# Two further columns for the linear layer's first matmul in every slot

## Chip, cores and metric

The kernel runs on one core of a Trainium2 chip. The metric is the time on the device in microseconds, from the first to the last instruction of the core and what lies around them; it is given as the median of several runs. One execution was taken with the hardware profiler; the rows further down come from it.

## What is computed

Thirty-two graphs of 256 nodes with 384 features each go through two layers of a graph network, and then through a residual sum and a layer norm. Cut to what matters:

```python
B, S, H, L = 32, 256, 384, 2
h = x
for l in range(L):
    m_left  = einsum('bsh,oh->bso', h, W_left[l])
    m_right = einsum('bsh,oh->bso', h, W_right[l])
    u_left  = einsum('bih,bjh->bij', h, m_left) / sqrt(H)
    u_right = einsum('bih,bjh->bij', h, m_right) / sqrt(H)
    u = u_left * upper_or_diagonal(adj) + u_right * transpose(strict_upper(adj))
    e = exp(u) * adj
    attention = e / (sum(e, axis=2) + 1e-10)
    h_lin = einsum('bsh,oh->bso', h, W_lin[l]) + b_lin[l]
    ctx = attention @ h_lin
    h = relu(layer_norm(ctx, ln_a[l], ln_b[l]))     # std with ddof=1, eps 1e-3
out = layernorm(x + h)
```

## The kernel before

One **slot** is one layer of one graph. Four graphs form a quad and run through eight **phases**: phases 0 to 3 are layer 0 of the four, phases 4 to 7 layer 1. Eight quads make 64 slots. A slot's `half` is its phase modulo 2: even phases use the first of two buffers `ht` for the transposed activations, odd phases the second. There is no scheduler: each engine runs a hand-written list of steps for each slot, and semaphores order the engines among each other.

Every product is made of three passes over fp32r numbers that are split into a high and a low part (high by high, low by high, high by low), so each product of a 128-row block with a depth of 384 is nine matmuls. TensorE's list for slot s is:

- `project(s, 0..2)` (line 453): the activations times W_right and W_left, 54 matmuls of 256 columns. Here the activations `ht` stream through and the weights `wr`, `wl` are held. The very first of the slot is widened by `FURTHER = 2` columns, to 258.
- `context` of the slot before (line 508): 12 matmuls of 384 or 386 columns.
- `linear(s, 0)` and `linear(s, 1)` (line 467): the first 256 of the 384 output columns of the linear layer, 18 matmuls, with `ht` held and the weights `wt` streaming. Only the first matmul of `linear(s, 0)` is widened, by `FURTHER_LIN`.
- `scores(s, 0)` and `scores(s, 1)`: for each half of the rows, nine matmuls for the last 128 columns of the linear layer together with one block of scores (line 482), and nine for the other two blocks of scores (line 488); all of 256 columns.

That is 54 + 12 + 18 + 36 = 120 matmuls a slot. In slots 1 to 3 of the first quad three transposes (line 417) stand between `linear(s, 0)` and `linear(s, 1)` in addition.

VectorE's work around this: line 811 adds the bias to the linear layer, line 820 masks the scores, lines 829 and 833 weigh the exponentials, line 844 measures the context. `project(s, 0)` may start once VectorE has masked the first half of the scores of the slot before and has added its first bias, because it writes the same banks of PSUM. ScalarE makes the exponentials and the high parts of most operands, GpSimd low parts and masks, and the sync engine issues the DMAs.

The tables for the opening widths, and the line that uses the second one:

```python
FURTHER = 2
FURTHER_LIN = ((0, 2), (4, 6))      # [layer][half]
wide = S + FURTHER_LIN[s.layer][s.half] if i == 0 and k == 0 and a == b else S
```

So the first matmul of the linear layer has 256 columns in phases 0 and 2, 258 in phases 1 and 3, 260 in phases 4 and 6, and 262 in phases 5 and 7. The columns beyond 256 are weights that follow in memory; their products land in the part of the bank that `scores` writes from new later in the slot.

Of the kernel before, what the change touches and what calls it, by code (L numbers as in the profile page):

```python
# [66 lines left out]
def build(nc, x, adj, w_left, w_right, w_lin, b_lin, ln_a, ln_b, out):  # L67
    B, S, H = x.shape
# [11 lines left out]
    QUARTERS = P // TILE  # L80
    LINE = 64
    FURTHER = 2
    FURTHER_LIN = ((0, 2), (4, 6))
    ROW = L * H + 2 * S
    DDOF = (H / (H - 1.0)) ** 0.5

    with ExitStack() as ctx:
# [322 lines left out]
        def _(pe):  # L410
# [47 lines left out]
            def linear(s, i):  # L458


                pe.wait_ge(g_lo_ready, s.done(NH, i + 1))
                if i == 0 and s.first_quad and s.stream == 0:
                    pe.wait_ge(wt_lo_ready, NH * (s.layer + 1))
                for k in range(NH):
                    for a, b in PASSES:
                        wide = S + FURTHER_LIN[s.layer][s.half] if i == 0 and k == 0 and a == b else S
                        nc.tensor.matmul(proj[i][:, 0:wide], ht[a][:, s.half, k, i * P:(i + 1) * P],  # L467
                                         wt[b][:, s.layer, k, 0:wide],
                                         start=(k == 0 and a == b), stop=(k == NH - 1 and b == "lo"))
# [48 lines left out]
            def slot(s):  # L518
                prev = s.shift(-1)
                project(s, 0)  # L520
                project(s, 1)
                if is_first(s):
                    transpose_lin(0, range(NH))
                project(s, 2)
                if not is_first(s):
                    context(prev)
                linear(s, 0)
                if s.first_quad and 1 <= s.phase <= NH:
                    transpose_lin(1, (s.phase - 1,))
                linear(s, 1)  # L530
                scores(s, 0)
                scores(s, 1)
# [589 lines left out]
```

## Time and profile before

| | us |
|---|---|
| median of 3 runs | 955.63 (955.35 to 956.04) |
| the profiled execution, its own time | 955.61 |
| its span, first to last instruction | 953.9 |
| TensorE busy | 939.6 |
| VectorE busy | 784.8 |
| ScalarE busy | 554.7 |
| GpSimd busy | 407.4 |

The span is what the rows cover; 1.7 us of the execution's time lie outside it. Matmuls are pipelined: one of 256 columns takes some 280 ns from its start to its end, but the next starts long before that end. What a matmul costs in a full row of them is the distance from one start to the next, and that is best read from the length of a stretch divided by the number of matmuls that start in it. (The counts in brackets in such rows also hold neighbours that reach into the stretch.)

### The profile page before, as it was taken

To read this page: it belongs to the slowest core of one execution; us is meant where nothing else is said; L and a number is where in the kernel's file an instruction comes from. 1 tells how busy PE (TensorE), PEld (TensorE's weight loads), DVE (VectorE), ACT (ScalarE), POOL (GpSimd) and SP (SyncE) were. 2 spreads that over 40 slices of the span, in tenths; PEclk is the share of its full clock that TensorE was granted. 3 is DMA by queue.
4 is the path that set the end of the run, shared out by engine and by line. 5 is a ranking of instruction groups with operands and counts; after the bars stand their busy time and mean duration, and the time that the engine had idled before them with its cause. 6 is when DMAs were issued, how large, how long until landed. Compare 5 with 4: busy or idle time off the path is not lost.

```text
span 953.9 us, 21285 instructions
## 1 busy us (share of the span) xinstructions
PE 939.6 (99%) x7739; PEld 938.4 (98%) x7739; DVE 784.8 (82%) x1750; ACT 554.7 (58%) x1217; POOL 407.4 (43%) x422
## 2 busy tenths in 40 slices
PE   9999999999999999999999999999999999999994
PEld 8999999999999999999999999999999999999994
DVE  6887988778987889878897788877898778887787
ACT  4665655655656656556556565555555555565565
POOL 2323564235632356324563246532555315553252
PEclk9999999999999999999999999999999999999998
DMA  8753244334352333514244251533416333352201
GB/s 178 193 116 74 65 97 123 66 74 87 75 145 45 77 85 81 147 51 78 68 107 121 61 93 43 145 84 72 90 41 154 85 72 73 61 145 78 46 8 60
DMA packets 305464, 85.01 MB, mean 89 GB/s; under 512 B 268240, under 2 KB 305360, under 8 KB 305360
## 3 DMA queue, kind: packets, MB, share of 16 engines
q1 hardware_dynamic: 304016, 82.87, 38.6%
q8 instruction: 61, 1.00, 0.4%
q10 hardware_dynamic: 1344, 0.79, 0.3%
q14 instruction: 43, 0.35, 0.1%
HBM read 58.46 MB, written 25.17 MB: 88 GB/s over the span
## 4 chain that ended last, share of the span: by engine, by line
PE 97%; DVE 1%; issue 1%; DMA 0%; ACT 0%; POOL 0%; POOLq 0%; DVEq 0%; ACTq 0%
PE both L453 28%; PE proj L453 14%; PE both L467 14%; PE ctx_ps L508 14%; PE both L488 14%; PE both L482 14%; DMA w_stage<-in_L_gnn_W_right 0%; PE ctx_ps L515 0%; DVE stats L844 0%; DVE zy L855 0%; PE spare L417 0%; POOL out_inv L1024 0%; POOL zy L1048 0%; DVE masked L820 0%; DVE hl_lo L838 0%
## 5 line engine op out<-in xcount | busy, mean ns | idle before, releaser
L1020 POOL TENSOR_TENSOR std<-moments,half 128x2 f32<-128x2 f32 x64 | 82.7, 1292 | 233.4 <-DVE moments L849 233.4
L1029 POOL TENSOR_TENSOR hl_lo<-hl_full,hl_hi 128x384 fp32r<-128x384 f32 x126 | 131.2, 1051 | 104.6 <-ACT hl_hi L615 104.6
L620 ACT ACTIVATE expd<-masked 128x256 f32<-128x256 f32 x128 | 53.6, 419 | 94.0 <-DVE masked L824 94.0
L467 PE MATMUL both<-wt_g_hi,ht_hi 128*128 128x256 f32 (+3 forms) x384 | 107.5, 280 | 0.0
L467 PE MATMUL both<-wt_g_hi,ht_lo 128*128 128x256 f32 x384 | 107.4, 280 | 0.0
L488 PE MATMUL both<-wt_g_lo,ht_hi 128*128 128x256 f32 x384 | 107.3, 280 | 0.0
L467 PE MATMUL both<-wt_g_lo,ht_hi 128*128 128x256 f32 x384 | 107.3, 279 | 0.0
L482 PE MATMUL both<-wt_g_hi,ht_hi 128*128 128x256 f32 x384 | 107.2, 279 | 0.0
L482 PE MATMUL both<-wt_g_lo,ht_hi 128*128 128x256 f32 x384 | 107.2, 279 | 0.0
L488 PE MATMUL both<-wt_g_hi,ht_hi 128*128 128x256 f32 x384 | 107.2, 279 | 0.0
L488 PE MATMUL both<-wt_g_hi,ht_lo 128*128 128x256 f32 x384 | 107.1, 279 | 0.0
L482 PE MATMUL both<-wt_g_hi,ht_lo 128*128 128x256 f32 x384 | 107.1, 279 | 0.0
L453 PE MATMUL both<-ht_hi,wr_hi 128*128 128x256 f32 (+1 forms) x384 | 106.9, 279 | 0.2 <-ACT ht_hi L581 0.2
L453 PE MATMUL both<-ht_hi,wr_lo 128*128 128x256 f32 x384 | 106.6, 278 | 0.0
L453 PE MATMUL both<-ht_lo,wr_hi 128*128 128x256 f32 x384 | 106.6, 278 | 0.0
L453 PE MATMUL both<-ht_hi,wl_lo 128*128 128x256 f32 x384 | 106.4, 278 | 0.0
L453 PE MATMUL both<-ht_hi,wl_hi 128*128 128x256 f32 x384 | 106.4, 278 | 0.0
L453 PE MATMUL both<-ht_lo,wl_hi 128*128 128x256 f32 x384 | 106.3, 278 | 0.0
L820 DVE TENSOR_TENSOR masked<-both,mask 128x384 f32<-128x384 f32 x128 | 71.0, 554 | 29.5 <-PE both L488 28.5
L829 DVE TENSOR_TENSOR expd<-expd,adj_t 128x256 f32<-128x256 f32 x128 | 88.0, 716 | 2.4 <-ACT expd L620 0.8
L641 ACT ACTIVATE zy<-zy,inv_std 128x384 f32<-128x384 f32 x62 | 34.9, 610 | 93.9 <-DVE zy L855 91.5
L610 ACT CAST wt_g_hi<-both 128x512 fp32r<-128x512 f32 x128 | 71.9, 580 | 28.0 <-PE both L453 27.6
(130 smaller groups left out, 3364.5 us busy)
## 6 DMA issues: line engine op xcount, KB each, us to landing
x_res<-in_x SPq DMA_DIRECT2D x32, 384.0 KB, 4.0
z_rows<-zy SPq DMA_DIRECT2D x32, 384.0 KB, 2.5
tiles<-z_rows SPq DMA_DIRECT2D x128, 96.0 KB, 3.0
tiles<-in_x SPq DMA_DIRECT2D x124, 96.0 KB, 3.2
out<-zy SPq DMA_DIRECT2D x31, 384.0 KB, 3.3
adj_tiles<-in_adj SPq DMA_DIRECT2D x128, 64.0 KB, 2.5
adj_stage<-in_adj SPq DMA_DIRECT2D x32, 256.0 KB, 3.4
w_stage<-in_L_gnn_W_lin SPq DMA_DIRECT2D x2, 576.0 KB, 6.3
```

The lines of the kernel that those rows point to most:

```text
L453: last = nc.tensor.matmul(proj[c][:, at:at + wide], w[a][:, s.layer, k, c, :], turned(ht[b], s)[:, k * S:k * S + wide], start=(step == 0), ...
L467: nc.tensor.matmul(proj[i][:, 0:wide], ht[a][:, s.half, k, i * P:(i + 1) * P], wt[b][:, s.layer, k, 0:wide], start=(k == 0 and a == b), st ...
L482: last = nc.tensor.matmul(proj[j][:, S:2 * S].rearrange("p (n r) -> p n r", n=2), ht[a][:, s.half, k, j * P:(j + 1) * P], third_columns(s, ...
L488: last = nc.tensor.matmul(score[j], ht[a][:, s.half, k, j * P:(j + 1) * P], g[b][:, k, (j + 1) * P:(j + 3) * P], start=(k == 0 and a == b) ...
L508: last = nc.tensor.matmul(ctx_ps[:, i, 0:wide], pt[a][:, j, i * P:(i + 1) * P], hl[b][:, j, 0:wide], start=(j == 0 and a == b), stop=(j == ...
L610: nc.scalar.copy(g["hi"][:, c, :], proj[c][:, :]).then_inc(g_hi_ready, 1)
L620: nc.scalar.activation(expd[:, j, :], masked[:, j, j * P:j * P + S], ACT.Exp, scale=1.0 / TEMPER).then_inc(exp_ready, 1)
L641: nc.scalar.activation(yi, yi, ACT.Identity, scale=inv_std[:, i:i + 1]).then_inc(scaled_ready, 1)
L820: nc.vector.tensor_tensor(masked[:, j, :], score_row[j], mask[:, s.stream, j, :], ALU.mult).then_inc(masked_ready, 1)
L829: nc.vector.tensor_tensor(expd[:, j], expd[:, j], adj_t[:, s.stream, j], ALU.mult).then_inc(weighed_ready, 1)
L1020: nc.gpsimd.tensor_tensor(std[:, :], moments[:, :, 1], half[:, :], ALU.pow).then_inc(std_ready, 1)
L1029: nc.gpsimd.tensor_tensor(hl["lo"][:, i, 0:H], hl_full[:, i, :], hl["hi"][:, i, 0:H].bitcast(F32), ALU.subtract).then_inc(hl_lo_ready, 1)
```

## The change

The table of four numbers becomes one number, and the line that used the table uses it:

```diff
-    FURTHER_LIN = ((0, 2), (4, 6))
+    FURTHER_LIN = 2
```

```diff
-                        wide = S + FURTHER_LIN[s.layer][s.half] if i == 0 and k == 0 and a == b else S
+                        wide = S + FURTHER_LIN if i == 0 and k == 0 and a == b else S
```

The first matmul of the linear layer has 258 columns in every slot. It stays as it is in phases 1 and 3, gains two columns in phases 0 and 2, loses two in phases 4 and 6 and four in phases 5 and 7. Every engine has the same instructions in the same order as before; 48 matmuls differ in their width alone.

## Rows read from the trace of the kernel before

**Rows 1.** The page: span, TensorE's busy time, and its granted clock by slice.

```profile
span 953.9 us, 21285 instructions
...
PE 939.6 (99%) x7739; PEld 938.4 (98%) x7739; DVE 784.8 (82%) x1750; ACT 554.7 (58%) x1217; POOL 407.4 (43%) x422
...
PEclk9999999999999999999999999999999999999998
```

**Rows 2.** Waits of TensorE: who waited for whom; us in total, times, longest.

```profile
PE ctx_ps L515 <- ACT pt_hi L627: 1.6, 1, 1.6
```

**Rows 3.** Stretches, phases 0, 1, 4, 5: length, PE busy (matmuls), clock, DMA.

```profile
364.03:378.61 14.58, 14.58 (x122) 1.00 0.55 118
378.61:392.96 14.35, 14.35 (x121) 1.00 0.69 175
...
421.90:436.73 14.83, 14.83 (x122) 1.00 0.40 78
436.73:451.09 14.36, 14.36 (x122) 1.00 0.33 60
```

**Rows 4.** Linear, scores, next project: phases 0, 1, 4; then the context behind phase 4.

```profile
364.03:366.15 2.12, 2.12 (x20) 1.00 0.29 47
366.15:370.39 4.24, 4.24 (x38) 1.00 0.79 173
370.39:376.53 6.14, 6.14 (x57) 1.00 0.66 145
378.61:380.67 2.06, 2.06 (x20) 1.00 0.25 40
380.67:384.75 4.08, 4.08 (x39) 1.00 0.80 203
...
384.75:390.88 6.13, 6.13 (x56) 1.00 0.80 197
...
421.90:424.02 2.12, 2.12 (x20) 1.00 0.04 8
424.02:428.26 4.24, 4.24 (x38) 1.00 0.23 88
428.26:434.63 6.37, 6.37 (x57) 1.00 0.48 77
434.63:436.73 2.10, 2.10 (x15) 1.00 0.83 131
```

**Rows 5.** Groups of line 467 by form: columns, count, busy us, mean ns, idle.

```profile
L467 PE MATMUL both<-wt_g_hi,ht_hi 128*128 128x256 f32 x336 | 94.0, 280 | 0.0
...
L467 PE MATMUL both<-wt_g_hi,ht_hi 128*128 128x262 f32 x16 | 4.5, 283 | 0.0
L467 PE MATMUL both<-wt_g_hi,ht_hi 128*128 128x260 f32 x16 | 4.5, 281 | 0.0
L467 PE MATMUL both<-wt_g_hi,ht_hi 128*128 128x258 f32 x16 | 4.5, 281 | 0.0
```

**Rows 6.** Stretches in the first quad's phase 2: first nine matmuls, then the scores.

```profile
43.52:44.59 1.07, 1.07 (x11) 1.00 0.90 299
45.95:50.04 4.09, 4.09 (x39) 1.00 0.37 73
```

**Rows 7.** Stretches of whole quads, and the last quad without its last slot.

```profile
131.52:247.78 116.26, 116.26 (x962) 1.00 0.39 87
...
829.04:930.94 101.90, 101.90 (x842) 1.00 0.30 74
```

**Rows 8.** Timeline: masked scores of phases 7 and 0, project behind: start, us, instruction, wait.

```profile
472.27 0.56 DVE L820 TENSOR_TENSOR masked<-both,mask 128x384 f32<-128x384 f32 x1 [0.39 <-PE both L488]
...
485.17 0.55 DVE L820 TENSOR_TENSOR masked<-both,mask 128x384 f32<-128x384 f32 x1
...
486.64 0.28 PE L453 MATMUL both<-ht_hi,wr_hi 128*128 128x258 f32 x1
...
486.85 0.56 DVE L820 TENSOR_TENSOR masked<-both,mask 128x384 f32<-128x384 f32 x1 [0.22 <-PE both L488]
```

## The prediction, before the result was known

> **What bounds the kernel now.** I read the page first. TensorE is busy for 939.6 of 953.9 us, and its granted clock is at the upper level (2.4 GHz) in every slice but the last [rows 1]. Then its list of waits: four entries, 3.4 us in all, all ahead of the first slot or behind the last; the longest is the 1.6 us at the end [rows 2]. So no other engine holds TensorE back inside the 64 slots, and the time can only come from how fast TensorE's own row of matmuls runs.
>
> The third view is the busy time by stretch, one stretch a slot (from the first matmul of a slot's linear layer to that of the next). Every slot issues the same 120 matmuls of nearly the same widths, yet they do not take the same time [rows 3]: phases 0 and 2 take 14.58 us, phases 1 and 3 take 14.35, phases 4 and 6 take 14.83, phases 5 and 7 take 14.36 (one row stands for each pair). The only number in the code that follows this pattern is the one that the change edits: the further columns are 0, 2, 4 and 6 there.
>
> Cutting slots into their parts shows where it lies [rows 4]. The scores are 36 matmuls of 256 columns: 4.24 us in phases 0 and 4, that is 117.8 ns from one start to the next, but 4.08 us in phase 1, or 113.3 ns. These instructions are alike and their clock is 1.00 in both. So TensorE runs in one of two cadences, about 4.4 ns apart, and keeps its cadence for dozens of matmuls. What switches it is a matmul of another width. In phase 0 the linear layer opens with 256 columns and runs slowly (2.12 us for 18), the scores stay slow, and the next slot's project, which opens with 258, is fast: 6.14 us for 54 matmuls, 113.7 ns each. In phase 4 the linear layer opens with 260 and is slow, the scores are slow, and project stays slow despite its 258 (6.37 us, 118.0 ns each). With 258 in phase 1 linear and scores are fast. The opening matmul itself is no dearer: 280 ns for 256 columns, 281, 281 and 283 for 258, 260 and 262 [rows 5].
>
> **The change, part by part.** In 48 of the 64 slots one matmul changes its width: 256 to 258 in phases 0 and 2, 260 to 258 in phases 4 and 6, 262 to 258 in phases 5 and 7. Nothing is added, removed or moved, on any engine or queue. The two columns that it writes beyond the first 256 are written anew by the scores, and what waits ahead of the linear layer covers them already, so there is no new wait. The columns' own price is nothing that counts: 280 against 281 ns [rows 5]; at 1 ns for each of 16 slots it is under 0.02 us.
>
> What counts is the cadence that 258 leaves behind, and here I choose by the nearest row. Every linear layer is entered out of a context of the slot before, and that takes 2.08 us where project was fast (phase 1's 14.35 less its parts of 2.06, 4.08 and 6.13) [rows 3, 4]. From such an entry 258 gave the fast cadence in every phase 1 and 3. So I take 14.35 us, phase 1's row, for all phases. Phases 0 and 2 give 0.23 us each, phases 4 and 6 0.48 us each (their project is then entered from fast scores, as it is behind phase 1), phases 5 and 7 0.01 us each: 2 x 0.23 + 2 x 0.48 + 2 x 0.01 = 1.44 us a quad.
>
> Is it the columns, or is it that phases 0, 2, 4 and 6 use the first of the two activation buffers? The first quad answers that in part [rows 6]. In its phase 2 three transposes of 128 columns stand in the middle of the linear layer; the nine matmuls before them took 1.07 us (118.9 ns each, slow), and the scores behind them 4.09 us (113.6 ns, fast), out of the same first buffer. So that buffer can run fast, and an odd instruction is enough to bring it there.
>
> The sum. The six quads from 131.52 to 829.04 us each take as long as the first of them, 116.26 us, to 0.01 [rows 7]; they give 6 x 1.44 = 8.64. The last quad has seven full slots, 101.90 us [rows 7], and gives 1.43; its last slot 0.01. In the first quad phase 0 gives 0.23, phases 4 to 7 together 0.98, and phase 2 only what its first nine matmuls lose, 9 x (118.9 - 113.3) ns = 0.05; phases 1 and 3 have their 258 already. That is 1.26. Together 8.64 + 1.43 + 0.01 + 1.26 = 11.34 us. The profiled execution took 955.61 us (953.9 of span and 1.7 around it), 0.02 us from the median of the runs, 955.63. So the forecast is 955.6 - 11.3 = **944.3 us**.
>
> Who is late next? VectorE. At the tightest place, project of the slot behind phase 0, its masked scores end at 485.17 + 0.55 = 485.72, and project starts at 486.64, 0.92 us later [rows 8]. With fast matmuls project would start 0.23 us earlier, which leaves 0.69. Over that whole slot, from its masked scores at 472.27 to the next at 486.85, of which it waited 0.22 for TensorE, VectorE needs 14.36 us [rows 8], against the 14.35 of a fast slot: it would lag by 0.01 us there. The dearest bound I can build lets VectorE shed no wait at all through phases 4 to 7 and lose the 0.23 and two times 0.48 that the slots get shorter, 1.19 us in all: less the 0.92 that is 0.27 us of waiting in each of seven quads, 1.9 us. I take nothing, since it does wait for TensorE in each of the slots around [rows 8]; the bound goes into the range. The other bound lies below: rows with two decimals can be 0.005 us off in each of 48 slots, 0.2 us, and the runs shown reach 0.3 us below their median; 0.5 in all.
>
> [...]
>
> **The rivals.**
> 1. *Width alone, or the buffer, sets the time.* If the first buffer (phases 0, 2, 4, 6) is slow however the linear layer opens, nothing but phases 5 and 7 changes, 16 x 0.01 us, and the time is 955.5 us. For it: in the quads behind the first, all slow phases do use that buffer. Against it: the fast scores of [rows 6]. [...]
> 2. *Only one layer switches.* In layer 0 the 258 is seen to switch, in layer 1 never tried. If phases 4 to 7 keep their times, what is left is 15 x 0.23 + 0.05 = 3.5 us: 952.1 us. The other way round (layer 1 alone) 955.6 - 16 x 0.48 - 16 x 0.01 = 947.8 us.
> 3. *Slower: 262 was needed in layer 1.* Phases 5 and 7 are the only ones entered from a slow project (their context takes 2.10 us instead of 2.08 [rows 4]), and they have the widest opening. If 258 does there what 260 does in phases 4 and 6, all of layer 1 runs at 14.83: 16 x (14.83 - 14.36) = 7.5 us lost, less layer 0's 3.5: 959.6 us. It decides as soon as more than seven of the 16 slots fall back. Against it: if phases 4 and 6 turn fast, their project and context are no longer slow, so phases 5 and 7 are entered like phase 1.
>
> **How the numbers follow.** All slots fast, 944.3 us (943.8 to 946.2): 0.79. Rival 1, 955.5: 0.05. Rival 2, 952.1: 0.06, and 947.8: 0.03. Rival 3, 959.6: 0.07. The range leaves out rivals 1 and 3 and the 952.1, 0.18 in all, and reaches to the 947.8: from 943.8 to 948.0 us. A measurement of this kernel tells about 0.2% (1.9 us) from no change. Faster by more than that: 0.79 + 0.09 = 0.88; the same: 0.05; slower: 0.07.
>
> **What would show it.** Right: 64 opening matmuls of 258 columns; every slot from the second quad on at 14.35 us, a quad at 114.8, scores at 4.08 and project at 6.13 in every phase; TensorE's waits as before. If phases 0 and 2 stay at 14.58, rival 1 or the second form of rival 2 holds; if phases 5 and 7 rise to 14.83, rival 3. A wait of TensorE's L453 on VectorE's L820 or L811 would show that VectorE has become late, which I deny. The forecast is wrong if a slot behind a fast opening is found slow: then the cadence hangs on something that these rows do not separate from the width.

## The result, and the profile after

The changed kernel takes 945.58 us (median of 4 runs, 945.21 to 945.97) against 955.74 for the kernel before (4 runs): a ratio of 0.9893, with a 95% interval of 0.9879 to 0.9908. That is 10.2 us less, where 11.3 were forecast.

The page of the changed kernel, the lines of [rows 1]:

```profile
span 943.9 us, 21285 instructions
...
PE 929.0 (98%) x7739; PEld 927.9 (98%) x7739; DVE 773.4 (82%) x1750; ACT 554.5 (59%) x1217; POOL 407.0 (43%) x422
...
PEclk9999999999999999999999999999999999999998
```

TensorE has as many instructions as before, at the same granted clock, and is busy for 10.6 us less. Stretches of the changed kernel, columns as in [rows 3]: first one slot each of phases 0 and 4 of the fourth quad, then the whole quad.

```profile
361.20:375.56 14.36, 14.36 (x122) 1.00 0.55 120
...
418.62:432.97 14.35, 14.35 (x122) 1.00 0.39 78
```

```profile
361.20:476.03 114.83, 114.83 (x962) 1.00 0.39 88
```

From the second quad on every phase has phase 1's time of before, and a quad takes 114.83 us instead of 116.26. Scores and next project of phases 0 and 4, as in [rows 4]:

```profile
363.26:367.34 4.08, 4.08 (x39) 1.00 0.81 179
367.34:373.47 6.13, 6.13 (x57) 1.00 0.66 149
...
420.67:424.76 4.09, 4.09 (x39) 1.00 0.19 71
424.76:430.89 6.13, 6.13 (x57) 1.00 0.52 92
```

The scores of phase 0 went from 4.24 to 4.08 us and project behind phase 4 from 6.37 to 6.13: not a wait that fell away, but dozens of unchanged matmuls that each start some 4.4 ns sooner. The waits of TensorE in the changed kernel show the same end [rows 2], and at the start a landing of the first loads that the kernel before did not wait for:

```profile
PE ctx_ps L515 <- ACT pt_hi L627: 1.6, 1, 1.6
...
PE spare L417 <- DMA w_stage<-in_L_gnn_W_lin: 0.5, 1, 0.5
```

VectorE is the next in line. The timeline of the place of [rows 8]:

```profile
468.01 0.56 DVE L820 TENSOR_TENSOR masked<-both,mask 128x384 f32<-128x384 f32 x1 [0.22 <-PE both L488]
...
481.09 0.54 DVE L820 TENSOR_TENSOR masked<-both,mask 128x384 f32<-128x384 f32 x1
482.17 0.28 PE L453 MATMUL both<-ht_hi,wr_hi 128*128 128x258 f32 x1
482.45 0.54 DVE L820 TENSOR_TENSOR masked<-both,mask 128x384 f32<-128x384 f32 x1
```

The masked scores end at 481.63 and project starts 0.54 us later (0.92 before, 0.69 forecast). The second masking no longer waits for TensorE, and starts 14.44 us after that of the slot before, so VectorE lags by 0.09 us here. TensorE does not feel it.

### The profile page after: what moved, and what is told of

Read it like the earlier page. It is cut to its first block, busy times and chain, and to the rows that moved or that the text cites. A ratio compares the mean times of both kernels' runs of the same rounds, so it can differ in the third digit from the quotient of the medians.

```text
span 943.9 us, 21285 instructions
## 1 busy us (share of the span) xinstructions
PE 929.0 (98%) x7739; PEld 927.9 (98%) x7739; DVE 773.4 (82%) x1750; ACT 554.5 (59%) x1217; POOL 407.0 (43%) x422
## 4 chain that ended last, share of the span: by engine, by line
PE 97%; DMA 1%; DVE 1%; issue 1%; POOL 0%; SPq 0%; ACT 0%; POOLq 0%; DVEq 0%; ACTq 0%
PE both L453 27%; PE ctx_ps L508 14%; PE proj L453 14%; PE both L467 14%; PE both L488 14%; PE both L482 14%; DMA w_stage<-in_L_gnn_W_lin 1%; PE ctx_ps L515 0%; DVE stats L844 0%; DVE zy L855 0%; PE spare L417 0%; SPq L355 0%; POOL out_inv L1024 0%; POOL zy L1048 0%; DVE masked L820 0%
## 5 line engine op out<-in xcount | busy, mean ns | idle before, releaser
L467 PE MATMUL both<-wt_g_hi,ht_hi 128*128 128x256 f32 (+1 forms) x384 | 106.6, 278 | 0.0
L467 PE MATMUL both<-wt_g_hi,ht_lo 128*128 128x256 f32 x384 | 106.4, 277 | 0.0
L467 PE MATMUL both<-wt_g_lo,ht_hi 128*128 128x256 f32 x384 | 106.2, 277 | 0.0
L488 PE MATMUL both<-wt_g_lo,ht_hi 128*128 128x256 f32 x384 | 106.2, 276 | 0.0
L488 PE MATMUL both<-wt_g_hi,ht_lo 128*128 128x256 f32 x384 | 106.0, 276 | 0.0
L482 PE MATMUL both<-wt_g_hi,ht_hi 128*128 128x256 f32 x384 | 106.0, 276 | 0.0
L482 PE MATMUL both<-wt_g_hi,ht_lo 128*128 128x256 f32 x384 | 106.0, 276 | 0.0
L482 PE MATMUL both<-wt_g_lo,ht_hi 128*128 128x256 f32 x384 | 106.0, 276 | 0.0
L488 PE MATMUL both<-wt_g_hi,ht_hi 128*128 128x256 f32 x384 | 106.0, 276 | 0.0
L1048 POOL TENSOR_TENSOR zy<-zy,c_row 128x384 f32<-128x384 f32 x62 | 63.4, 1043 | 56.0 <-ACT zy L641 56.0
```

What stands on the lines that cost most here:

```text
L482: last = nc.tensor.matmul(proj[j][:, S:2 * S].rearrange("p (n r) -> p n r", n=2), ht[a][:, s.half, k, j * P:(j + 1) * P], third_columns(s, ...
L488: last = nc.tensor.matmul(score[j], ht[a][:, s.half, k, j * P:(j + 1) * P], g[b][:, k, (j + 1) * P:(j + 3) * P], start=(k == 0 and a == b) ...
L1048: nc.gpsimd.tensor_tensor(yi, yi, c_row[:, :], ALU.add).then_inc(affine_ready, 1)
```

## The experiments

**One layer at a time.** The theory was that each opening sets the cadence of its own slot. Layer 0 alone, then layer 1 alone:

```diff
-    FURTHER_LIN = 2
+    FURTHER_LIN = ((2, 2), (4, 6))      # l0_only; l1_only: ((0, 2), (2, 2))
```

> Only layer 0 is changed: the linear layer opens with 258 columns in phases 0 to 3, and with 260 and 262 in phases 4 and 6, 5 and 7 as before. Theory (the opening width alone sets the cadence, each slot for itself): phases 0 to 3 at 14.35 us, 4 and 6 at 14.83, 5 and 7 at 14.36; from the second quad on a quad gets 0.45 shorter, some 3.5 us in all, about 952.2 us. Rival (the gain needs an unbroken row of fast slots, so a slow slot in layer 1 spoils the phase 0 that follows): phase 0 stays at 14.58 and the time is near 954.

> Only layer 1 is changed: 256 and 258 columns in phases 0 and 2, 1 and 3 as before, 258 in phases 4 to 7. Theory: phases 4 to 7 at 14.35 us, phases 0 and 2 still at 14.58; a quad gets 0.97 shorter, 7.8 us in all, about 947.9 us. Rival (an unbroken row is needed): phase 4 or 6 stays at 14.83 and the time is 951 or more. With the other run: the two gains should add up to what the whole change gives in its slots, 11.2 us.

Layer 0 alone: 953.12 us (6 runs), ratio 0.9971 (0.9959 to 0.9983). Layer 1 alone: 948.38 us (4 runs), 0.9924 (0.9907 to 0.9941). Phases 0, 4 and 5 of the fourth quad, layer 0 alone and then layer 1 alone:

```profile
363.62:377.97 14.35, 14.35 (x122) 1.00 0.53 120
...
421.03:435.86 14.83, 14.83 (x122) 1.00 0.39 77
435.86:450.22 14.36, 14.36 (x122) 1.00 0.34 61
```

```profile
361.11:375.69 14.58, 14.58 (x122) 1.00 0.54 118
...
418.98:433.33 14.35, 14.35 (x122) 1.00 0.40 79
433.33:447.68 14.35, 14.35 (x121) 1.00 0.35 62
```

Each phase shown has the time that the theory gives it, beside neighbours of either kind; no unbroken row is needed. The medians are 2.7 and 7.5 us below the kernel before and add up to 10.2; layer 0 alone gained less than the 3.5 expected. From the first linear layer to that of the last slot the two profiles take 913.65 and 908.87 us against 916.88, which is 3.23 and 8.01 us less, 11.2 together.

**A scale of widths.** One kernel gives the linear layer's opening another width in each quad, a second one does so for project's opening, with 258 in the linear layer:

```diff
-    FURTHER_LIN = 2
+    FURTHER_LIN = (2, 0, 4, 6, 8, 10, 12, 2)      # scan_lin, by quad
...
-    FURTHER = 2
+    FURTHER = (2, 0, 4, 6, 8, 10, 12, 2)          # scan_proj, by quad
```

> One profile as a scale: the further columns of the linear layer's opening are the same in all slots of a quad and go from quad to quad 2, 0, 4, 6, 8, 10, 12, 2 (project opens with 258 throughout). Theory (what counts is the width modulo 4): quads with 2, 6 and 10 are fast, 14.35 us a slot and 114.8 a quad; 0, 4, 8 and 12 are slow in linear and scores, 14.58 to 14.83 a slot, 116.6 to 118.7 a quad. Rival (262 was fast only because phases 5 and 7 were entered from a slow project; only 258 is right from a fast entry): the quad with 6 is slow, 14.58 or 14.83 a slot, and so is the one with 10.

> The same scale for the first matmul of project, with the linear layer at 258 throughout: its further columns go from quad to quad 2, 0, 4, 6, 8, 10, 12, 2. Theory (a cadence, once there, is kept until a matmul of another width; modulo 4 decides): 0 leaves the fast cadence as it is, so does 2, 6, 10, and 4, 8, 12 turn project slow: 6.37 us instead of 6.13 for its 54 matmuls, 2.10 instead of 2.08 for the context behind, linear and scores fast again; 14.61 a slot, 116.9 a quad. Rival (the border between scores and project itself breaks the cadence, and 258 is needed there as it is in linear): 0 is slow as well, 14.61 a slot.

Phase 2 of the quads with 0, 4, 6, 8 and 12 further columns for the linear layer, then of those with 0, 4, 8 and 12 for project (the others take 14.35 to 14.37 us):

```profile
159.95:174.53 14.58, 14.58 (x121) 1.00 0.33 83
277.10:291.94 14.84, 14.84 (x122) 1.00 0.32 81
394.82:409.18 14.36, 14.36 (x122) 1.00 0.33 84
509.73:524.10 14.37, 14.37 (x122) 1.00 0.33 84
...
739.57:753.93 14.36, 14.36 (x122) 1.00 0.33 84
```

```profile
160.71:175.32 14.61, 14.61 (x122) 1.00 0.33 85
276.80:291.15 14.35, 14.35 (x122) 1.00 0.34 86
...
506.58:520.96 14.38, 14.38 (x122) 1.00 0.33 84
...
736.51:750.88 14.37, 14.37 (x122) 1.00 0.33 83
```

My rule "modulo 4" fell: 8 and 12 columns are fast in the linear layer, and so are 4, 8 and 12 in project. The rival on the linear layer fell too: 262 is fast out of fast slots. In the linear layer 0 and 4 are the slow ones; in project it is 0 alone, which is the rival there. 258 is not singular, it is merely among the cheapest that work (8 columns for project cost 0.03 us a slot).

**No further columns.** Both numbers set to 0:

```diff
-    FURTHER = 2
-    FURTHER_LIN = 2
+    FURTHER = 0
+    FURTHER_LIN = 0
```

> No further columns anywhere: project and the linear layer both open with 256. Theory (a border between two kinds of matmuls with an opening of 256 drops TensorE into the slow cadence, and it stays there until a wider opening): all of a slot is slow, linear 2.12 us, scores 4.24, project 6.36 or 6.37, 14.83 a slot, 118.7 a quad; 0.48 us in each of some 62 slots above the changed kernel's 945.6 us: 975 us. Rival (the two openings of 256 cancel out, as the cadence is one of two and each border flips it): project comes out fast, slots at 14.58 or less, 960 us or less.

Two runs gave 962.30 and 974.34 us: the same program at two speeds, 12 us apart, at the same granted clock. The profile is of the first. Scores and project of one of its slots:

```profile
398.05:402.14 4.09, 4.09 (x39) 1.00 0.20 73
402.14:408.49 6.35, 6.35 (x56) 1.00 0.61 142
```

Neither side had this way: scores fast, project slow, and 14.62 a slot. The other run's time is near the 975 us of slots that are slow throughout; it has no profile, so this is argued from the time alone. So an opening of 256 does not simply leave the row slow; what it does depends on what it meets.

**The same instructions with two histories.** That was put into one execution: two pairs of quads without any further columns, one entered out of fast slots, the other out of slots that 260 columns keep slow.

```diff
-    FURTHER = 2
-    FURTHER_LIN = 2
+    FURTHER = (2, 0, 0, 2, 0, 0, 2, 2)             # by quad
+    FURTHER_LIN = (2, 0, 0, 4, 0, 0, 2, 2)
```

> One profile. The run without any further columns gave 962.3 us in one execution and 974.3 in another; in its profile a slot takes 14.62 us, with fast linear and scores and a slow project. Here the further columns of project and linear go from quad to quad (2, 2), (0, 0), (0, 0), (2, 4), (0, 0), (0, 0), (2, 2), (2, 2). The second and third quad, without any, are entered out of fast slots; the fifth and sixth, also without any, out of slots that 260 columns keep slow throughout (14.83). Theory (what an opening of 256 does depends on the cadence that it meets, and the row then repeats what it began with): the second and third quad take 14.62 a slot, the fifth and sixth 14.83, the same instructions at two speeds within one execution. Rival (one execution has one way, set by chance at its start): all four quads are alike. Second rival (a history is forgotten within a slot or two): the four end up alike after their first slots.

Phase 2 of the second, third, fifth and sixth quad:

```profile
160.53:175.15 14.62, 14.62 (x122) 1.00 0.33 84
277.49:292.11 14.62, 14.62 (x122) 1.00 0.33 82
513.01:527.84 14.83, 14.83 (x122) 1.00 0.32 81
631.62:646.45 14.83, 14.83 (x121) 1.00 0.33 83
```

Identical slots repeat one of two ways, each for 15 slots in a row, 0.21 us apart, by what stood ahead of them. Neither chance at the program's start nor forgetting fits this. But the spacing at the entry does not decide, though the theory had it so. Project and, behind its context, the linear layer at the border into the second quad, then at the border into the fifth, and last the next slot's project:

```profile
122.81:129.17 6.36, 6.36 (x56) 1.00 0.04 7
...
131.29:133.35 2.06, 2.06 (x20) 1.00 0.28 45
...
475.14:481.28 6.14, 6.14 (x57) 1.00 0.00 0
...
483.36:485.48 2.12, 2.12 (x20) 1.00 0.29 46
...
489.72:496.08 6.36, 6.36 (x56) 1.00 0.68 169
```

All of these projects and linear layers open with 256 columns. The second quad's first linear layer came out of a slow project and was fast; the fifth's came out of a fast one and was slow. Both of the fifth quad's projects stand behind slow scores (4.24 us), and the first is fast, the second slow. So rows of one spacing can carry different histories, and the spacing alone does not tell what an opening will do.

**Which matmul is the wider one.** A scale over the quads:

```diff
+    WIDENED = ((0,), (9,), (0, 1), (0, 1, 2), range(9), (0, 9), (), (0,))      # by quad
...
-                        wide = S + FURTHER_LIN if i == 0 and k == 0 and a == b else S
+                        wide = S + FURTHER_LIN if i * 9 + k * 3 + PASSES.index((a, b)) in WIDENED[s.quad] else S
```

> One profile as a scale: which matmuls of the linear layer have 258 columns goes from quad to quad: the first; the tenth (the first of its second half) alone; the first two; the first three; the first nine; the first and the tenth; none; the first. Theory (each wider matmul is a chance to leave the slow cadence, wherever it stands): the tenth alone gives nine slow matmuls (1.06 us) and is fast from there, 14.40 us a slot; two, three, nine and first with tenth are fast, 14.35 and 1 ns more for each further widened one; none is 14.58. Rival (the columns since the border add up, so two times 2 are as bad as the 4 of the scale before): the first two, and the first with the tenth, give 14.83, or 14.58 with a fast project. Second rival (only the border itself can be mended): the tenth alone stays slow, 14.58.

Phase 2 of the second to the seventh quad: the tenth alone; the first two; then, past the first three (14.37 us), nine; first and tenth; none. Then the scores of the case "first and tenth".

```profile
159.50:173.90 14.40, 14.40 (x122) 1.00 0.34 86
274.60:288.96 14.36, 14.36 (x121) 1.00 0.33 85
...
504.61:519.02 14.41, 14.41 (x121) 1.00 0.33 86
620.19:634.75 14.56, 14.56 (x122) 1.00 0.34 88
736.67:751.25 14.58, 14.58 (x121) 1.00 0.32 83
```

```profile
622.29:626.53 4.24, 4.24 (x39) 1.00 0.23 83
```

The tenth alone brings a slow row back in mid-layer, as the theory has it, so the border itself is not what must be mended. Nine wider ones cost 0.06 us a slot more than one (14.41 against 14.35), some 7 ns for each further one where 1 ns was expected. But the theory missed one case: after a first one, a tenth that is wider turns the fast row slow, scores 4.24 us. A wider matmul does not heal; it switches, and can switch the wrong way. The rival's sum of columns fits that quad and fails at the first two (14.36 us).

**The first quad, and the start.** Phases 1 to 3 of the first quad have three transposes within the linear layer. Two kernels widen the matmul behind them as well, and the changed kernel was profiled a second time:

```diff
+    BEHIND = (0, 0, 2, 6)                # behind_turns, by phase; behind_all: (0, 2, 2, 2)
...
-                        wide = S + FURTHER_LIN if i == 0 and k == 0 and a == b else S
+                        further = FURTHER_LIN if i == 0 else BEHIND[s.phase] if s.first_quad and s.phase < STREAMS else 0
+                        wide = S + further if k == 0 and a == b else S
```

> The changed kernel, and besides in the first quad's phases 2 and 3 the first matmul behind the three transposes (the opening of the linear layer's second half) has 258 and 262 columns. In the changed kernel phases 1 to 3 of that quad take 14.73, 14.91 and 14.89 us, the last two with slow scores (4.24). Theory (the border behind the transposes leaves TensorE slow as any border can, and a wider opening mends it): scores of 4.08 in both, each slot 0.16 to 0.2 shorter, 0.35 us in all, which the profile shows and the time hardly: 945.2 against 945.6. Rival (the waits of those slots, not the cadence, make them long): nothing changes.

> The changed kernel once more, on the same chip as the others. Its slots should take as long as before to the hundredth, 14.35 us, a quad 114.83. What varies is the way to the first linear layer, which took 15.25 us in its first profile and 14.06 in that of the kernel before. Theory (that is the landing of the first loads, and varies from run to run): a value between 13.8 and 15.3 comes out, and it falls in line with the other kernels of this study, 14.3 to 14.8. Rival (the change itself makes the start later): 15.2 again.

> The changed kernel with 258 columns also behind the three transposes in phases 1, 2 and 3 of the first quad. The run before mended phases 2 and 3 (14.70 and 14.71 us instead of 14.89) and left phase 1 at 14.89. Theory: all three at 14.70 with scores of 4.08, some 0.55 us less than the changed kernel in its second profile, 944.9 against 945.5 in time, which the runs can hardly tell apart. Rival (a second wider opening within one linear layer makes a fast row slow, as in the scale before where the first and the tenth were widened): some of the three get scores of 4.24 and stay at 14.89.

First quad: phases 1 and 3 of the changed kernel in its second profile; phases 2 and 3 of the kernel with 2 and 6; phases 1 to 3 of the one with 2 in all three:

```profile
28.78:43.67 14.89, 14.89 (x125) 1.00 0.76 140
...
58.55:73.44 14.89, 14.89 (x124) 1.00 0.38 88
```

```profile
43.19:57.89 14.70, 14.70 (x124) 1.00 0.63 161
57.89:72.60 14.71, 14.71 (x124) 1.00 0.38 88
```

```profile
29.33:44.02 14.69, 14.69 (x124) 1.00 0.77 164
44.02:58.72 14.70, 14.70 (x124) 1.00 0.62 139
58.72:73.42 14.70, 14.70 (x124) 1.00 0.31 76
```

Behind the transposes a wider opening takes 0.18 to 0.20 us from each slot that has one. The times, 944.74 (944.03 to 945.34) and 944.66 (944.13 to 945.38), are below the 945.47 (944.59 to 945.93) of the changed kernel, but the runs overlap: a gain in the slots that the time does not prove. The first linear layer began at 15.25 us in the first profile of the changed kernel and at 14.19 in its second, against 14.06 before. So the late start of that first profile does not come with the change.

## Why the prediction was right, and where it was not

*TensorE's own row bounds the kernel, and the time lies in two cadences.* Right. From the first linear layer to that of the last slot the profiles show 930.94 - 14.06 = 916.88 us before and 920.98 - 15.25 = 905.73 after: 11.15 us of the forecast 11.34.

*258 brings the fast cadence into every phase.* Right, at 14.35 us everywhere from the second quad on, 1.43 us a quad for 1.44. Rival 1 (width alone, or the buffer) fell with phases 0, 2, 4 and 6. Rival 2 fell as both layers switch, each for itself. Rival 3 fell with layer 1 alone: phases 5 and 7 are fast with 258, entered from fast slots; the scale showed that 262 would be as well. What 258 does behind a slow project like phase 4's no run shows. The Trainium skill ("TensorE: Matmul & The Clock Gate", Back-to-back issue gap) gives 109.2 ns for 256 columns as the gap of an isolated warm matmul, and says that in a stream of weight loads and matmuls both set the spacing. This kernel is such a stream, with as many weight loads as matmuls (PEld and PE x7739). Its rows after, 4.08 us for 36 matmuls, give 113.3 ns, and the history run gives two values for the same width in one execution.

*The first quad gives 1.26 us.* Mis-sized: 1.17 in the first profile (116.30 against 117.47 us), 0.81 in the second (116.66). The step that failed is "phase 2 only what its first nine matmuls lose" and phases 1 and 3 as they were. I took the fast scores behind the transposes as given; in the first profile of the changed kernel phase 2 took 14.91 us instead of 14.73, with slow scores, and phase 1 14.72 instead of 14.89. The scores behind the transposes come out either way; in the five slots of the two runs that had a wider matmul there they were fast.

Phase 0 of that quad held 0.23 of the 1.26 us, and there the change does not decide. With layer 1 alone, where this slot still opens with 256 columns, it took 14.36 us; in the second profile of the changed kernel, with 258, it took 14.59. The two slots, then the second one's project, and two matmuls out of that project:

```profile
14.28:28.64 14.36, 14.36 (x123) 1.00 0.87 222
...
14.19:28.78 14.59, 14.59 (x122) 1.00 0.84 218
...
20.34:26.68 6.34, 6.34 (x56) 1.00 0.87 227
...
22.39 0.33 PE L453 MATMUL both<-ht_hi,wr_hi 128*128 128x256 f32 x1
22.56 0.28 PE L453 MATMUL both<-ht_hi,wr_lo 128*128 128x256 f32 x1
```

The scores were fast (4.08 us) and project began fast. Then one matmul started 0.17 us behind the one before it, with no wait in the profile, and the rest of project ran at the slow spacing. Here no matmul of another width stood at the switch, so a matmul of another width, as the prediction had it, is not the only thing that switches the row.

*The same 1.7 us around the span, and the same start.* Not so in the profiled execution. Of 11.15 us in the slots 1.19 were lost to the later first linear layer and 0.36 outside the span (945.97 - 943.9 = 2.07 us), and a few hundredths gained behind the last slot: 9.64 us, from 955.61 to 945.97. The start varies from run to run, as the second profile shows. The part outside the span was 1.7 to 2.7 us in the eight runs of the changed kernel; I have no cause for it.

*VectorE is late next, but not too late.* Right in kind: 0.54 us are left where 0.69 were forecast, its lag there is 0.09 us instead of 0.01, and no wait of TensorE on it came up inside the slots of the changed kernel.

The reason I gave was right only for what had to be forecast, 258 columns behind a fast context. As a rule it falls short: behind scores of 4.24 us in both phases, project opened with 258 is fast in phase 0 (6.14 us) and slow in phase 4 (6.37) of the kernel before [rows 4], and the borders of the history run say the same. Why a wider matmul switches, and why 4 further columns keep the linear layer slow while 8 do not, the runs do not show. It stays open.

## What to carry to other kernels

When one engine is busy throughout and waits for nothing, cut its time into stretches of equal work and compare them: equal instructions that take different times are the lead, and one changed opening per slot was worth 1.1% here. Where a row has such cadences, try a small scale, a value for each repetition within one kernel; a single profile then shows which values work. Look at the slots and not at the sum of a few runs, and do not reason from one value to the next: in the linear layer 2 worked, 4 did not, and 6 to 12 worked again. Give each value several slots, as what it does can depend on the slot before.

## What was unexpected in the hardware

In this kernel's rows TensorE keeps one of two spacings for matmuls of 256 columns at the full granted clock, 113.3 or 117.8 ns, for dozens of matmuls: 15 identical slots ran at 14.62 us and 15 others, the same instructions, at 14.83, by what stood ahead of them. The spacing does not tell all of that history: the same opening behind two rows of the slow spacing gave 6.14 us in one place and 6.37 in another. Without any further columns one program ran at 962.30 and at 974.34 us. A wider matmul in mid-row can slow a fast row (the scores behind took 4.24 us instead of 4.08), and so can one matmul that starts some 50 ns late.
